# A new order of work on all five engines of a cross-attention and quantized feed-forward kernel

**Profiler page.** How to read it: one execution, slowest core, us unless ns; L and a number is a source line. 1 busy time by engine, 2 the same in 40 slices (tenths; PEclk the granted TensorE clock), 3 DMA queues, 4 the chain that set the end, 5 groups by cost and what they waited for, 6 DMA issues and landing times.

```text
span 683.2 us, 13949 instructions
## 1 busy us (share of the span) xinstructions
PE 641.6 (94%) x4793; PEld 421.4 (62%) x4856; DVE 576.9 (84%) x1055; ACT 526.5 (77%) x1460; POOL 514.7 (75%) x653
## 2 busy tenths in 40 slices
PE   7989999888999999999999999999999999899987
PEld 6755876555666666666666666656666656555533
DVE  5687879888799988998799988999789889999894
ACT  2378668937988777877988778877988679998764
POOL 3196995588787699776977699776967676889975
PEclk9899999999999999999999999999999999999999
DMA  8980320133234333143334343153232330344336
GB/s 290 384 337 32 109 54 9 40 86 79 67 71 116 89 97 71 31 120 87 66 70 116 85 100 70 24 125 84 71 71 71 70 70 9 82 85 91 76 74 152
DMA packets 109285, 65.38 MB, mean 96 GB/s; under 512 B 90855, under 2 KB 90855, under 8 KB 108575
## 3 DMA queue, kind: packets, MB, share of 16 engines
q1 hardware_dynamic: 108159, 64.49, 36.3%
q10 hardware_dynamic: 1056, 0.00, 0.1%
HBM read 35.12 MB, written 8.39 MB: 64 GB/s over the span
## 4 chain that ended last, share of the span: by engine, by line
PE 49%; ACT 13%; POOL 12%; DVE 11%; DMA 7%; issue 5%; SPq 2%; POOLq 0%; DVEq 0%; ACTq 0%
PE ps_a L528 12%; PE ps_z L632 8%; PE ps_y L655 8%; PE ps_a L560 5%; ACT prob L1089 4%; PE ps_t L591 4%; DMA q_xT<-q_x 3%; PE ps_a L603 3%; POOL hid L2172 3%; PE ps_s L581 3%; POOL prob L2161 3%; POOL q_h L2177 3%; DMA xn<-in_x_dram 2%; DVE hs L1562 2%; DMA out_dram<-x 2%
## 5 line engine op out<-in xcount | busy, mean ns | idle before, releaser
L1089 ACT ACTIVATE prob<-ps_s,nmax 128x120 f32<-128x120 f32 x512 | 179.2, 380 | 42.8 <-DVE nmax L1508 38.6
L2161 POOL TENSOR_TENSOR prob<-prob,pinv 128x480 f32<-128x480 f32 x128 | 127.6, 1006 | 62.5 <-DVE pinv L1513 62.0
L632 PE MATMUL ps_z<-w1T,q_xT 128*128 128x512 bf16 x426 | 113.2, 379 | 11.9 <-DMA q_xT<-q_x 5.3
L1089 ACT ACTIVATION_READ_ACCUMULATOR prob<-ps_s,nmax 128x1 f32 x512 | 115.3, 225 | 0.0
L655 PE MATMUL ps_y<-w2T,q_hT 128*128 128x512 bf16 x439 | 105.0, 380 | 2.2 <-DMA q_hT<-q_h 1.8
L1505 DVE COPY_PREDICATED_SCALAR ps_s<-hidden_key,masked_c 128x480 f32 x128 | 90.5, 707 | 7.6 <-PE ps_s L581 7.3
L1554 DVE SCALAR_TENSOR_TENSOR hid<-ps_z,y_deq,b_row 128x512 f32<-128x512 f32 x116 | 85.7, 739 | 10.9 <-PE ps_z L632 9.0
L1061 ACT COPY probT<-ps_t 120x512 f32<-120x512 f32 x128 | 77.2, 603 | 18.6 <-PE ps_t L591 13.7
L1508 DVE TENSOR_REDUCE nmax<-ps_s 128x4 f32<-128x480 f32 x128 | 84.1, 657 | 4.4
L591 PE MATMUL ps_t<-ident,prob 128*120 128x128 f32 x512 | 78.3, 276 | 4.2 <-POOL prob L2161 2.7
L591 PEld LDWEIGHTS ps_t<-ident,prob 128*120 128x120 f32 x512 | 60.9, 138 | 27.6 <-issue 6.0
(11 more groups left out here) (193 smaller groups left out, 1377.0 us busy)
## 6 DMA issues: line engine op xcount, KB each, us to landing
x<-in_x_dram SPq DMA_DIRECT2D x32, 256.0 KB, 3.0
out_dram<-x SPq DMA_DIRECT2D x32, 256.0 KB, 2.7
xn<-in_x_dram SPq DMA_DIRECT2D x7, 1024.0 KB, 6.4
hid<-in_L_ffn_w_dram SPq DMA_DIRECT2D x4, 1024.0 KB, 10.2
w2T<-in_L_ffn_w_dram SPq DMA_DIRECT2D x2, 1024.0 KB, 12.5
ctx_k<-in_ctx_dram SPq DMA_DIRECT2D x8, 240.0 KB, 3.0
ctx_k<-in_mask_Bx1xSxS_ik_dram SPq DMA_DIRECT2D x7, 240.0 KB, 3.6
xn<-in_x_dram SPq DMA_DIRECT2D x4, 256.0 KB, 4.8
```

Source lines behind the costliest of these rows:

```text
L632: last = nc.tensor.matmul(bank[:], q_xT[:, k % 3, i], w1T[:, i, c * CH:(c + 1) * CH], start=(i == 0), stop=(i == KD - 1))
L1089: last = nc.scalar.activation(prob[:, n % 3, g * S2:(g + 1) * S2], ps_s[n % HG][:, g * S2:(g + 1) * S2], ACT.Exp, bias=nmax[:, n % 4, g:g ...
L2161: gp.tensor_tensor(pr, pr, pinv[:, n % 4].unsqueeze(2).to_broadcast([P, HG, S2]), ALU.mult).then_inc(s["prob_ready"], 1)
```

**Starting point.**

| what | value |
|---|---|
| time, median of 3 (lowest to highest) | 684.69 us (683.33 to 685.0) |
| span of the profiled execution | 683.2 us |
| TensorE matmuls busy | 641.6 us (94%) |
| VectorE busy | 576.9 us (84%) |
| ScalarE busy | 526.5 us (77%) |
| GpSimd busy | 514.7 us (75%) |
| share of the chain that ended last: TensorE, ScalarE, GpSimd, VectorE, transfers | 49%, 13%, 12%, 11%, 7% |

**Task.**

```python
Q, K, V = proj(layernorm(x), wq, bq), proj(ctx, wk, bk), proj(ctx, wv, bv)
scores = einsum('bhqd,bhkd->bhqk', Q, K) / sqrt(32)
attn = softmax(where(mask == 0, 1e-9, scores))
x = x + einsum('bhqk,bhkd->bhqd', attn, V) @ wo + bo
def bitlinear(x, w, b):
    return act_quant(rmsnorm(x)) @ weight_quant(w).T + b
x = x + bitlinear(gelu(bitlinear(layernorm(x), w1, b1)), w2, b2)
```

**Change tried.** The helper calls on SyncE, TensorE, ScalarE, VectorE and GpSimd are put in another order, from behind the first scores to the end. No call is added, dropped or altered, and no buffer or semaphore count changes. The loop's part for SyncE is given in full, with parts of the other engines:

```diff
 # SyncE, the loop
             for a in range(2, 6):
+                turn_x(4 * a - 3)
                 store(4 * a - 6)
-                turn_x(4 * a - 3)
+                store(4 * a - 5)
                 load_residual(4 * a)
                 turn_x(4 * a - 2)
                 turn_h(4 * a - 4)
+                load_residual(4 * a + 1)
                 load_x(a + 2)
-                store(4 * a - 5)
-                store(4 * a - 4)
                 turn_x(4 * a - 1)
                 turn_h(4 * a - 3)
                 load_mask(a + 1)
-                load_residual(4 * a + 1)
+                store(4 * a - 4)
                 load_ctx(a + 2)
                 load_residual(4 * a + 2)
+                turn_x(4 * a)
                 turn_h(4 * a - 2)
                 store(4 * a - 3)
                 load_residual(4 * a + 3)
-                turn_x(4 * a)
                 turn_h(4 * a - 1)
...
 # TensorE, before the loop
+            project_out(2)
             ffn_up(0, 3)
-            project_out(2)
-            turn_xn(2, 1)
             turn_probs(15)
+            ffn_up(1, 0)
             project_ctx(2, "k", wk_s)
             turn_probs(16)
-            ffn_up(1, 0)
+            ffn_up(1, 1)
+            turn_xn(2, 1)
+            scores(5)
+            turn_xn(2, 2)
             attend(3)
-            ffn_up(1, 1)
-            scores(5)
+            ffn_up(1, 2)
...
 # TensorE, the loop
-                ffn_up(4 * a - 3, 2)
+                scores(4 * a + 1)
+                turn_xn(a + 1, 2)
+                ffn_up(4 * a - 3, 3)
+                project_out(4 * a - 1)
                 turn_probs(16 * a + 1)
-                turn_xn(a + 1, 2)
-                scores(4 * a + 1)
-                ffn_up(4 * a - 3, 3)
+                ffn_up(4 * a - 2, 0)
+                turn_xn(a + 1, 3)
...
 # GpSimd, the loop
+                ln1_factors(a + 2, 0, 4, 3 * a + 9)
+                normalize(16 * a + 9)
+                normalize(16 * a + 10)
+                ln1_apply((0, 1))
                 h_factor(4 * a - 3)
-                normalize(16 * a + 8)
-                normalize(16 * a + 9)
-                ln1_factors(a + 2, 0, 4, 3 * a + 9)
+                round_x(4 * a)
                 round_h(4 * a - 2)
-                normalize(16 * a + 10)
+                y_factor(4 * a)
                 normalize(16 * a + 11)
-                round_x(4 * a)
+                ln1_apply((2, 3))
...
 # VectorE, the drain
             softmax_max(99)
             evac_up(21, 1)
-            ln2_scales(22)
+            evac_down(19)
             invert_sums(98)
-            evac_down(19)
             oT_low(23)
```

More of the change, by code:

```diff
@@ L397, in _ @@
             load_residual(2)
+            load_residual(1)
+            load_mask(1)
+            load_residual(4)
             load_residual(3)
-            load_mask(1)
             load_ctx(2)
-            load_residual(4)
             turn_x(0)
+            turn_x(1)
             load_residual(5)
-            turn_x(1)
             load_x(3)
@@ L407, in _ @@
             turn_h(0)
+            turn_x(3)
             store(0)
-            turn_x(3)
             turn_h(1)
             load_mask(2)
+            turn_x(4)
             load_residual(6)
+            store(1)
+            load_ctx(3)
             turn_h(2)
-            load_ctx(3)
-            store(1)
-            turn_x(4)
             load_residual(7)
@@ L442, in _ @@
             turn_x(21)
+            turn_x(22)
+            store(19)
+            load_residual(25)
             load_residual(24)
             turn_h(20)
[L445 to L448, removed]
             store(20)
@@ L451, in _ @@
             load_mask(7)
-            turn_h(22)
+            turn_h(21)
+            load_residual(26)
             turn_x(24)
             store(21)
-            load_residual(26)
+            load_residual(27)
+            turn_h(22)
             turn_x(25)
+            store(22)
             turn_h(23)
+            load_residual(28)
             turn_x(26)
-            store(22)
-            load_residual(27)
+            turn_h(24)
+            turn_x(27)
             store(23)
-            turn_h(24)
-            load_residual(28)
             load_residual(29)
-            turn_x(27)
             turn_h(25)
@@ L473, in _ @@
             load_residual(31)
+            turn_x(30)
             turn_h(27)
-            turn_x(30)
             turn_x(31)
             turn_h(28)
-            store(26)
             turn_h(29)
@@ L481, in _ @@
             turn_last(0)
+            turn_last(1)
+            store(26)
             store(29)
-            turn_last(1)
             store(28)
@@ L790, in _ @@
             turn_probs(20)
-            project_out(3)
-            turn_xn(2, 3)
-            scores(6)
             project_ctx(2, "v", wv_s)
             ffn_up(2, 0)
+            scores(6)
             attend(4)
             ffn_up(2, 1)
+            ffn_down(0, 0)
+            ffn_up(2, 2)
             turn_probs(21)
-            ffn_down(0, 0)
+            project_q(2, 0)
+            ffn_up(2, 3)
             ffn_down(0, 1)
-            ffn_up(2, 2)
-            project_q(2, 0)
+            project_out(4)
             turn_probs(22)
+            ffn_up(3, 0)
             turn_keys(2)
-            ffn_up(2, 3)
-            project_out(4)
+            project_q(2, 1)
             turn_probs(23)
-            ffn_up(3, 0)
-            project_q(2, 1)
+            ffn_up(3, 1)
             ffn_down(1, 0)
@@ L865, in _ @@
                 ffn_up(4 * a - 2, 2)
-                turn_probs(16 * a + 5)
                 scores(4 * a + 2)
+                project_q(a + 1, 0)
+                turn_probs(16 * a + 6)
+                ffn_up(4 * a - 2, 3)
+                project_out(4 * a)
+                ffn_up(4 * a - 1, 0)
                 turn_keys(a + 1)
[L869 to L872, removed]
+                project_q(a + 1, 1)
@@ L896, in _ @@
                 ffn_down(4 * a - 2, 1)
+            ffn_up(20, 2)
             turn_probs(93)
-            ffn_up(20, 2)
+            turn_xn(7, 0)
             scores(24)
-            turn_xn(7, 0)
+            ffn_up(20, 3)
             turn_probs(94)
-            ffn_up(20, 3)
             project_out(22)
             turn_xn(7, 1)
-            turn_probs(95)
             ffn_up(21, 0)
             project_ctx(7, "k", wk_s)
+            turn_probs(95)
+            ffn_up(21, 1)
             ffn_down(19, 0)
+            ffn_down(19, 1)
             turn_probs(96)
             attend(23)
-            ffn_up(21, 1)
-            ffn_down(19, 1)
+            ffn_up(21, 2)
+            turn_xn(7, 2)
+            scores(25)
             turn_probs(97)
-            ffn_up(21, 2)
-            scores(25)
-            turn_xn(7, 2)
+            ffn_up(21, 3)
             turn_probs(98)
-            ffn_up(21, 3)
+            turn_xn(7, 3)
             project_out(23)
-            turn_xn(7, 3)
+            ffn_up(22, 0)
             turn_probs(99)
-            ffn_up(22, 0)
             project_ctx(7, "v", wv_s)
             ffn_down(20, 0)
-            turn_probs(100)
             attend(24)
             ffn_up(22, 1)
+            turn_probs(100)
             ffn_down(20, 1)
+            project_q(7, 0)
             turn_probs(101)
             ffn_up(22, 2)
+            turn_keys(7)
             scores(26)
-            project_q(7, 0)
-            turn_keys(7)
+            ffn_up(22, 3)
             turn_probs(102)
-            ffn_up(22, 3)
             project_out(24)
@@ L955, in _ @@
             project_q(7, 3)
+            turn_probs(108)
             ffn_up(24, 1)
+            attend(26)
+            scores(28)
+            ffn_up(24, 2)
+            turn_probs(109)
             ffn_down(22, 0)
[L958 to L963, removed]
             turn_probs(110)
             ffn_up(24, 3)
+            ffn_down(22, 1)
             project_out(26)
+            turn_probs(111)
             ffn_up(25, 0)
-            turn_probs(111)
+            attend(27)
             ffn_up(25, 1)
-            attend(27)
             turn_probs(112)
@@ L973, in _ @@
             ffn_up(25, 2)
+            turn_probs(113)
             scores(29)
-            turn_probs(113)
-            ffn_up(25, 3)
             turn_probs(114)
             ffn_down(23, 1)
+            ffn_up(25, 3)
+            turn_probs(115)
+            project_out(27)
             ffn_up(26, 0)
-            project_out(27)
-            turn_probs(115)
+            attend(28)
+            turn_probs(116)
             ffn_up(26, 1)
-            turn_probs(116)
-            attend(28)
+            ffn_down(24, 0)
             ffn_up(26, 2)
-            ffn_down(24, 0)
+            scores(30)
             turn_probs(117)
             ffn_up(26, 3)
-            scores(30)
             turn_probs(118)
-            ffn_down(24, 1)
             ffn_up(27, 0)
@@ L1729, in _ @@
             softmax_max(13)
+            residual(1)
+            invert_sums(12)
```

(218 more changed lines are left out.)

636 lines of the change are left out of this document (306 added, 330 removed).

**Effect.** Run time went down by 2.4%.

The kernel takes 667.7 us (median of 4 runs, 665.92 to 668.7). Against the kernel before, run on the same chip (684.81 us), the ratio is 0.976, with a 95% interval of 0.9734 to 0.9785: by this ratio 16.4 us less, so faster.

What follows compares the result with a forecast made beforehand. The prediction took TensorE to bound the kernel where most of the change acts, so only its idle time could shrink: 684.7 - 3 (before the loop) - 2 (loop) - 2 (drain) + 3 (new waits) = 680.7 us, range 672 to 690 us.

Steps and rivals of the forecast that it cites:

- Before the loop, 3 us forecast: In the transition before the loop, earlier transposes of x and later-placed scores and output projections were to save 3 us.
- In the loop, 2 us forecast: In the loop, turn_x(4a) ahead of a store and a residual load, its tile rounded earlier: 0.5 us per pass, 2 us.
- Behind the loop, 2 us forecast: In the drain, where the chain runs on GpSimd with pauses, earlier bias additions and statistics were to give 2 us.
- 3 us set aside for new waits: An allowance of 3 us of loss for new waits, set against the savings of the new order.
- The strongest rival: In the loop, store(4a-5) ahead of turn_x(4a-2) makes that transpose 2 to 3 us late each pass: about 694 us.
- GpSimd's pauses: In the drain the chain runs on GpSimd, with pauses such as 2.11 us ahead of a bias addition.

**Why the prediction was wrong.**

The direction was right, and so in the main was its ground, that TensorE sets the pace and that its idle time shrinks: 12.6 of the 16.5 us that the three stages lost are idle time of TensorE. The forecast was 680.7 us with a range of 672 to 690; measured were 667.7 us. The main cause of the gain is that TensorE waited less, above all before the loop and behind it: there its idle time fell from 21.54 to 9.50 us. From the first product of the feed-forward block to the loop it fell from 8.62 to 2.13 us (84.74 to 78.16 us in all), and from the loop to the last first product from 12.92 to 7.37 us (168.97 to 161.31 us in all). With the new order in one stage alone the kernel took 677.69 us (before the loop), 680.57 us (in it) and 676.91 us (behind it); the three ratios multiply to 0.977, and the whole change has 0.976.

- **Before the loop, 3 us forecast: mis-sized.** This is the first step that failed. Two single waits of TensorE, of 1.74 and 1.97 us, were counted, and the rest of its idle time was taken to stay. The new order alone there gained 6.1 us by its ratio (0.9911) and 6.6 us by the profile. Of the other waits, 1.4 us for ScalarE's copies and 1.0 us for GpSimd's probabilities went as well, and 1.1 us for exponentials became 0.5. The transpose queued behind a load, put ahead of it in the old kernel, gave 2.1 us by the ratio (0.4 to 3.8), so that reading was sound for one part.
- **In the loop, 2 us forecast: right in size, wrong in its reason.** The order there alone gave 3.1 us by its ratio (1.7 to 4.6) and 2.0 us by the profile. That the size came out is in part luck, for the reason given was a transpose that went ahead of a store and a load in SyncE's list. In the new kernel with SyncE's old list the loop took 305.48 us instead of 306.23, so that place gave nothing. TensorE did wait 3.5 us for transposes of x in the four old passes, and no such wait stands in the new ones, nor in those with SyncE's old list; the gain has to come through the lists of the other engines, and which of them was not separated. GpSimd's earlier rounding of the same tile, the other half of the reason, was not run alone.
- **Behind the loop, 2 us forecast: the largest mis-sized term.** The new order alone gave 6.6 us by its ratio (0.9903) and, in the profile of the whole change, 7.7 us. Idle time of TensorE had been read in a stretch of 60 us that showed 5.75 of it; the whole drain held 12.92 us. Its idle time explains 5.6 us of the 7.7; the other 2.1 us are in its busy time, whose ends are modelled in the profile. The Trainium skill (Perfetto Trace Analysis, Tensor Engine Instruction) says that the profiler estimates the end of a matmul. The traces here fit that: both drains have 1198 records, and the three kinds with the most busy time take the same on average in both (380, 379 and 275 ns), so the products did not become shorter. What those 2.1 us are stays open.
- **3 us set aside for new waits: new waits came, but no loss.** In the drain TensorE's wait for transposes of x grew from 0.3 to 2.7 us. In the loop waits of 0.2 to 0.8 us came for ScalarE and GpSimd, 2.4 us in all, in the place of the 3.5 us for transposes, so its idle time fell by only 0.6 us there. The gains above have these waits in them already, and every stage still became shorter. The strongest rival, a store ahead of a transpose in the loop with 2 to 3 us lost in each pass, did not happen: the four passes together became 2.3 us shorter.

Taken by the ratios, the terms came out at 6.1, 3.1 and 6.6 us with nothing to set against them, where 3, 2 and 2 us with 3 us against them had been set.

The forecast took GpSimd's pauses for what held the old drain, such as one of 2.11 us ahead of a bias addition, which was a wait for a residual loaded from DRAM. They did shrink (its waits for reciprocals there from 20.6 to 9.8 us), and the chain of waits came to rest on GpSimd at 609.31 instead of 585.41 us. But moving six late reciprocals forward in the old kernel gave 683.69 us beside 682.88, no difference: the next group made GpSimd wait 4.8 us instead. And the old kernel with VectorE's new list alone behind the loop took 718.65 us. So it is shown that the drain's gain comes from the new order behind the loop, and that neither of these two parts gives it alone. That shorter pauses of GpSimd are its cause is argued only. Of TensorE's own waits in the old drain, 5.0 us for results of VectorE, 1.8 us for transposes of rounded hidden tiles and 1.7 us for GpSimd's probabilities are gone in the new one. Before and behind the loop no run exchanged one list without making that stage slower than the old one (GpSimd's old list before and behind the loop, all else new: 721.84 us); which list carries how much stays open.

The forecast did not look at one more cause, and the trace has it: VectorE waiting for GpSimd inside its own instructions. VectorE's subtraction ahead of the rounding of x took 9.53 us for the ten tiles of the old drain and 4.99 us for those of the new one. In the old drain one that began at 551.97 us, while GpSimd worked from 551.72 to 553.69 us, took 2.00 us; in the new one, with GpSimd standing still, one took 0.48 us. The Trainium skill (SBUF — State Buffer, SBUF: two separate sides) describes a pair of ports that VectorE and GpSimd can only use in turn, each for a whole instruction. The trace agrees: all 14 of these subtractions that took over 650 ns in the kernel before ended 0.28 us after a GpSimd instruction that was running when they began. Five of the ten lay on the chain of waits of the old drain, with 6.1 us; two lay on that of the new one, with 1.0 us. At 0.48 us each the five would have taken 2.4 us, so by this estimate up to 3.7 us of the drain's 7.7 us could come from here. That is a possible cause and not a shown one, as no run changed it alone. GpSimd's side hardly changed: its scaling of probabilities took 1006 ns on average before and 996 ns after.

**What to carry to other kernels.**

Before you size a reordering, sum the bottleneck engine's idle time by stages cut at the same work, over the whole of each stage. Here two named waits held 3.7 of the 8.6 us before the loop, and a sample of 60 us held 5.75 of the 12.92 us behind it. An order laid out over all engines won back three quarters of the first sum and two fifths of the second, while a single wait removed may only bring up the next one.

Lists that were laid out together are best changed together: the kernels in which one engine's list in a stage did not fit the others were 4.6 to 5.8% slower than the kernel before, more than the whole new order gained. The one exception was SyncE's list in the loop, which could be swapped at no cost. Such mixed kernels tell little of a list's worth, whereas kernels that are new in one stage and old in the others add up and can be read.

**What the runs showed of the hardware.**

Waiting cost twice in the kernels that mixed old and new lists. The granted clock of TensorE was 1.00 of its 2.4 GHz in the transition before. In the new kernel with GpSimd's old list it was 0.93 there, and TensorE's busy time for the same products rose from 76.12 to 80.25 us, beside 97.29 - 80.25 = 17.04 us of waits. The old kernel with two exponentials of ScalarE put ahead of two copies shows it from near, in stretches before and after a wait of TensorE of 3.30 us that ended at 118.61 us (the third number from the end is the clock):

```profile
98.51:108.51 10.00, 9.77 (x106) 6.78 (x107) 9.00 (x19) 8.75 (x37) 7.12 (x8) 1.00 0.01 2
108.51:118.61 10.10, 6.75 (x28) 3.60 (x28) 7.74 (x15) 9.48 (x26) 4.32 (x8) 0.95 0.07 13
118.61:128.61 10.00, 8.79 (x89) 5.96 (x91) 5.13 (x10) 6.03 (x16) 4.50 (x8) 0.71 0.01 2
```

The mean of 0.71 in the 10 us after the wait is a mixture of both levels, 2.4 and 1.2 GHz. The Trainium skill (TensorE: Matmul & The Clock Gate, Terms) names a monitor that watches how busy TensorE is and gates its clock; the trace agrees, as the clock fell in the stretch with the wait and behind it, and not while TensorE was busy for 9.77 of 10 us.

A wait does not bring the clock down each time. In the old kernel TensorE waited 1.97 us until 169.12 us, and the clock stayed at 1.00. In the same kernel with one transpose issued ahead of a load it waited 1.98 us at the same place of its list, until 164.10 us, and the clock then fell to 0.50, or 1.2 GHz. Two us of the same products, in the old kernel and then in the other:

```profile
170.00:172.00 2.00, 2.00 (x10) 1.56 (x9) 1.97 (x5) 0.00 (x0) 1.67 (x5) 1.00 1.24 216
...
166.00:168.00 2.00, 2.00 (x6) 1.52 (x6) 1.95 (x4) 0.00 (x0) 1.72 (x5) 0.50 1.00 212
```

TensorE's busy time in the transition was 1.9 us longer with this, so a single profile can hold a loss of some 2 us that comes from the clock alone.

VectorE's subtraction of 128x512 float32 values took 0.48 us beside a standing GpSimd and up to 2.03 us beside a working one. The time is in VectorE's busy time, not in its waits, so a list of waits does not show it; the spread of one line's durations does.
